# Feed-forward steps placed one by one, and an opening with one-pass statistics and skewed batches

**Profile.** The page is one execution under the profiler, slowest core; times in us unless marked ns, Lnnn a source line. Parts: engine busy times, 40 slices in busy tenths (PEclk is TensorE's granted clock), DMA queues, the critical chain, the costliest instruction groups (busy, mean ns, idle before and its releaser), DMA issues.

```text
span 1857.0 us, 79494 instructions
## 1 busy us (share of the span) xinstructions
PE 1609.6 (87%) x30084; PEld 1124.7 (61%) x30084; DVE 1502.3 (81%) x3369; ACT 1431.6 (77%) x5312; POOL 933.0 (50%) x1837
## 2 busy tenths in 40 slices
PE   2489899899898898998998998998988989989976
PEld 2366666666566566666666666665666666666653
DVE  6698987988888778879879888888788798798763
ACT  3377978878878778779788788787787797797871
POOL 1176555456455455455554564554564554545530
PEclk9699999999999999999999999999999999999998
DMA  3022222222222222212222221222222222222210
GB/s 105 23 58 58 59 58 55 53 64 64 60 54 63 55 51 68 72 48 61 59 51 65 71 60 49 52 63 64 62 61 58 49 51 62 61 49 51 52 45 24
DMA packets 203419, 106.27 MB, mean 57 GB/s; under 512 B 33830, under 2 KB 200100, under 8 KB 203044
## 3 DMA queue, kind: packets, MB, share of 16 engines
q1 hardware_dynamic: 203044, 101.19, 21.7%
HBM read 18.38 MB, written 1.05 MB: 10 GB/s over the span
## 4 chain that ended last, share of the span: by engine, by line
PE 47%; ACT 28%; DVE 14%; issue 10%; SPq 1%; DMA 0%; ACTq 0%; DVEq 0%; POOL 0%
ACT exps L735 12%; PE ps L1312 11%; PE ps L1327 9%; PE ps L1190 6%; PE ps L1221 4%; PE ps L1350 4%; ACT attn_T L774 3%; PE ps L1373 3%; PE ps L1268 3%; PE ps L1181 3%; DVE neg_max L930 2%; ACT v_tokens L749 2%; PE ps L1255 2%; ACT gate_sb L708 2%; DVE rotated L991 2%
## 5 line engine op out<-in xcount | busy, mean ns | idle before, releaser
L735 ACT ACTIVATE exps<-ps,neg_max 128x64 f32<-128x64 f32 x1536 | 466.7, 329 | 168.2 <-DVE neg_max L930 167.7
L573 POOL TENSOR_TENSOR rotated<-rotated,twice_inv_norm 128x512 f32<-128x512 f32 x384 | 400.2, 1043 | 28.6 <-POOL twice_inv_norm L549 1.3
L537 POOL TENSOR_TENSOR correction<-seed 128x16 f32<-128x16 f32 x192 | 41.3, 215 | 622.6 <-ACT seed L764 622.6
L735 ACT ACTIVATION_READ_ACCUMULATOR exps<-ps,neg_max 128x1 f32 x1536 | 339.0, 221 | 0.0
L558 POOL TENSOR_TENSOR probs<-exps,inv_sum 128x256 f32<-128x256 f32 x384 | 236.0, 614 | 136.7 <-DVE inv_sum L936 135.2
L953 DVE TENSOR_TENSOR sin_part<-ps,rot 128x256 f32<-128x256 f32 x768 | 287.3, 416 | 15.6 <-ACT squares L783 15.6
L1312 PE MATMUL ps<-wqkv_high,shifted_low 128*128 128x512 f32 x576 | 269.8, 468 | 11.2 <-DVE rotated L991 6.5
L962 DVE TENSOR_REDUCE norm<-squares 128x8 f32<-128x512 f32 x384 | 260.6, 679 | 15.5 <-ACT squares L783 14.6
L982 DVE TENSOR_TENSOR ps<-ps,rot 128x512 f32<-128x512 f32 x384 | 266.8, 695 | 3.0 <-issue 0.7
L1221 PE MATMUL ps<-q_buf,v_moved 64*64 64x32 f32 x9216 | 216.6, 220 | 59.4 <-ACT exps L735 39.9
L991 DVE TENSOR_TENSOR rotated<-ps,sin_part 128x512 f32<-128x512 f32 x384 | 261.5, 681 | 3.6
(11 more groups left out here) (162 smaller groups left out, 3084.8 us busy)
## 6 DMA issues: line engine op xcount, KB each, us to landing
v_moved<-v_tokens SPq DMA_DIRECT2D x768, 64.0 KB
v_moved<-v_tokens SPq DMA_DIRECT2D x764, 32.0 KB, 2.4
wqkv_raw<-in_L_ffn_Wqkv_dram SPq DMA_DIRECT2D x48, 192.0 KB, 2.7
wo_sb<-in_L_ffn_Wo_dram SPq DMA_DIRECT2D x6, 512.0 KB, 5.5
shifted<-stream SPq DMA_DIRECT2D x24, 128.0 KB
shifted<-stream SPq DMA_DIRECT2D x24, 127.8 KB
w_sb<-in_L_ffn_W_dram SPq DMA_DIRECT2D x6, 341.0 KB
out_dram<-x_tok SPq DMA_DIRECT2D x4, 256.0 KB, 2.5
```

What stands on the lines that cost most here:

```text
L573: pool.tensor_tensor(rotated[:, cs, :].rearrange("p (h d) -> p h d", h=8), rotated[:, cs, :].rearrange("p (h d) -> p h d", h=8), twice_inv ...
L735: last = act.activation(exps[:, s % 2, j, :], ps[:, scores_bank(s), j * KT:(j + 1) * KT], ACT.Exp, bias=neg_max[:, s % 2, j:j + 1], accum_ ...
```

**Old kernel.**

| what | value |
| --- | --- |
| median of 3 runs | 1857.65 us (1855.99 to 1859.38) |
| profiled execution, own time | 1858.77 us |
| its span | 1857.0 us |
| busy: TensorE (PE) | 1609.6 us, 87% |
| busy: VectorE (DVE) | 1502.3 us, 81% |
| busy: ScalarE (ACT) | 1431.6 us, 77% |
| busy: GpSimd (POOL) | 933.0 us, 50% |
| DMA | 106.27 MB, mean 57 GB/s |

**Computes.**

```python
def xattn(memory, query, seq_mask, b):                  # opening
    logits = einsum('bhqd,bhkd->bhqk', Q * depth ** -0.5, K) + b[0] + -1e30 * (1.0 - mask)
    return einsum('bhqk,bhkd->bhqd', softmax(logits), V)
def attn_layer(x, Wqkv, qs, ksc, Wo):
    q, k, v = split(x @ Wqkv)                           # q, k: l2norm per head, scale, rotary
    sim = where(mask, -max, einsum(q, keys of this and the previous window) * 8)
    return (softmax(sim) @ v) @ Wo
def ffn_layer(x, g, bln, W1, b1, W2, b2):
    a, gate = split((layernorm(x) * g + bln) @ W1 + b1)
    return a * gelu(gate) @ W2 + b2

x = x + tanh(g_xattn) * xattn(ctx, layernorm(x), mask, b)
y = layernorm(x)
for i in range(6):
    y = attn_layer(shift_tokens(y), ...) + y            # shift: half of the channels come from the token before
    y = ffn_layer(shift_tokens(y), ...) + y
x = x + tanh(g_ffn) * y
```

**Patch.** In the opening, x comes in four loads issued by ScalarE, and small loads change their order. The mean and variance come from `bn_stats` and `bn_aggr`; the inverse root is made from Ln, Exp and a refinement instead of Sqrt and a division. The mask enters the logits as a first matmul; the sums of the exponentials come from a matmul with `heads`, and the division follows the product. GpSimd builds `value_diag`. The batches are skewed against one another. In the turns, `feed_forward` and `norm_feed_forward` fall into single functions that keep their instructions (`output_product`, `mean`, `variance`, `second_product`; `square_centred`, `std_seed`) and are called at other places. The second half of the output product, the block input, mean, centring, variance, GELU and the first linear parts go one slot later. VectorE takes the maximum before the norm sums in even slots, and the inverse sums before the rotary sum; TensorE turns the probabilities before the projection in odd slots; GpSimd takes the probabilities before the first refinement.

```diff
+            load_pieces(0, 0, 0)
             load_wo(0)
             load_ff(0)
-            for first in range(0, PIECES, 2):
+            for first in range(2, PIECES, 2):
                 load_pieces(0, first, first)
-            sp.wait_ge(stream_ready, BATCHES)
...
             def odd_slot(it, nominal, u, s, K):
+                normed_probs(it, nominal, u, s, K)
                 inverse_norms(it, nominal, u, s, 0)
-                normed_probs(it, nominal, u, s, K)
...
         def _(act):
-            act.wait_ge(small_in, 16 * 4)
+            for b in range(BATCHES):
+                act.dma_start(x_tok[:, b * BLOCKS:(b + 1) * BLOCKS, :], x[b].rearrange("(t p) c -> p t c", p=P)
+                              ).then_inc(x_in[b], 16)
...
+            def std_seed_x(n, b):
+                act.wait_ge(moments_ready, BATCHES * n + b + 1)
+                act.activation(h_seed[:, b, :], h_moments[:, b, :, 1], ACT.Ln, bias=ln_eps[:, :]).then_inc(log_var_x_ready, 1)
+                act.wait_ge(log_var_x_ready, BATCHES * n + b + 1)
+                act.activation(h_seed[:, b, :], h_seed[:, b, :], ACT.Exp, scale=-0.5).then_inc(std_seed_x_ready, 1)
...
+            std_seed_x(0, 0)
+            std_seed_x(0, 1)
+            xT_out(0)
+            std_seed_x(0, 2)
+            xT_out(1)
+            std_seed_x(0, 3)
+            xT_out(2)
+            xT_out(3)
             split_pair(0)
+            exponents_x(0)
+            exponents_x(1)
+            expT_out(0)
+            exponents_x(2)
+            expT_out(1)
+            exponents_x(3)
             split_pair(1)
+            expT_out(2)
+            std_seed_x(1, 0)
             split_pair(2)
+            expT_out(3)
+            stream_out(0)
+            std_seed_x(1, 1)
             split_pair(3)
+            stream_out(1)
+            std_seed_x(1, 2)
+            stream_out(2)
+            std_seed_x(1, 3)
+            stream_out(3)
...
+            def gelu(t):
+                act.wait_ge(gate_kept, 3 * t + 3)
+                act.activation(gate_sb[:, :, :], gate_sb[:, :, :], ACT.Gelu).then_inc(gelu_ready, 1)
+                act.preload_act_table_set(TABLES)
...
+            def square_centred(t):
...
+            def std_seed(t):
...
+            def even_slot(it, nominal, u, s, K, t1, t2):
+                if t2 is not None and (u, s) == (1, 0):
+                    gelu(t2)
                 if s == 0:
                     next_tokens(it, nominal, u, s)
                 turned_probs(it, nominal, u, s, K)
+                if (u, s) == (2, 2) and nominal < TURNS - BATCHES:
+                    split_next(1, it)
                 if (u, s) == (2, 0) and nominal < TURNS - BATCHES:
                     split_next(0, it)
                 turned_chunk(it, nominal, u, s, K)
                 exponents(it, nominal, u, s, K)
                 values_out(it, nominal, u, s)
                 log_norms(it, nominal, u, s)
-                if (u, s) == (2, 2) and nominal < TURNS - BATCHES:
-                    split_next(1, it)
+                if t1 is not None and (u, s) == (3, 2):
+                    std_seed(t1)
                 square_chunk(it, nominal, u, s, K)
                 seed_norms(it, nominal, u, s)
-                norm_feed_forward(it, nominal, u, s)
-            def odd_slot(it, nominal, u, s, K):
+            def odd_slot(it, nominal, u, s, K, t1, t2):
                 turned_probs(it, nominal, u, s, K)
-                if (u, s) == (0, 3):
-                    gelu(it, nominal, u, s)
                 turned_chunk(it, nominal, u, s, K)
                 exponents(it, nominal, u, s, K)
                 outputs_out(it, nominal, u, s)
                 square_chunk(it, nominal, u, s, K)
-                norm_feed_forward(it, nominal, u, s)
+                if t1 is not None and (u, s) == (3, 1):
+                    square_centred(t1)
...
+            def moments(n, b):
+                if n == 0:
+                    dve.wait_ge(x_in[b], 16)
+                else:
+                    dve.wait_ge(residual_ready, b + 1)
+                for i in range(BLOCKS):
+                    last = dve.bn_stats(h_stats[:, b, i, :], tiles[b][:, i, :])
+                last.then_inc(stats_ready, 1)
+                dve.wait_ge(stats_ready, BATCHES * n + b + 1)
+                for i in range(BLOCKS):
+                    last = dve.bn_aggr(h_moments[:, b, i, :], h_stats[:, b, i, :])
+                last.then_inc(moments_ready, 1)
+            def normed_x(n, b):
+                done = BATCHES * n + b + 1
+                dve.wait_ge(std_seed_x_ready, done)
+                dve.scalar_tensor_tensor(h_inv_std[:, b, :], h_moments[:, b, :, 1], LN_EPS, h_seed[:, b, :], ALU.add,
+                                         ALU.mult).then_inc(var_x_seeded, 1)
+                dve.wait_ge(var_x_seeded, done)
+                dve.tensor_tensor(h_inv_std[:, b, :], h_inv_std[:, b, :], h_seed[:, b, :], ALU.mult
+                                  ).then_inc(var_x_reseeded, 1)
+                dve.wait_ge(var_x_reseeded, done)
+                dve.scalar_tensor_tensor(h_inv_std[:, b, :], h_inv_std[:, b, :], -3.0, h_seed[:, b, :], ALU.add,
+                                         ALU.mult).then_inc(inv_std_x_ready, 1)
+                dve.wait_ge(inv_std_x_ready, done)
+                for i in range(BLOCKS):
+                    last = dve.tensor_scalar(h_x[b][:, i, :], tiles[b][:, i, :], h_moments[:, b, i, 0:1],
+                                             h_inv_std[:, b, i:i + 1], ALU.subtract, ALU.mult)
+                last.then_inc(x_normed, 1)
+            def logits_maximum(b):
+                dve.wait_ge(logits_ready, b + 1)
+                logits = ps[:, 2 * b:2 * b + 2, :].rearrange("p a n -> p (a n)").rearrange("p (m k) -> p m k", k=XKEYS)
+                dve.tensor_reduce(h_red[:, b, :], logits, AX, ALU.max).then_inc(logits_max_ready, 1)
+                dve.wait_ge(logits_max_ready, b + 1)
+                dve.tensor_scalar(h_red[:, b, :], h_red[:, b, :], xbias4[:, 0:1], None, ALU.add
+                                  ).then_inc(logits_max_biased, 1)
+                dve.wait_ge(logits_max_biased, b + 1)
+                dve.scalar_tensor_tensor(h_logit[b].rearrange("p (m k) -> p m k", k=XKEYS), logits, xbias4[:, 0:1],
+                                         wide(h_red[:, b, :], rows32), ALU.add, ALU.subtract
+                                         ).then_inc(logits_less_max, 1)
+            def attended_scale(b):
+                dve.wait_ge(attended_ready, b + 1)
+                dve.reciprocal(h_inv[:, b, :], ps[:, 2 * b + 1, 0:BLOCKS * XHEADS]).then_inc(inv_sums_ready, 1)
+                dve.wait_ge(inv_sums_ready, b + 1)
+                dve.scalar_tensor_tensor(h_T[b].rearrange("p a (h d) -> p (a h) d", d=XDEPTH),
+                                         ps[:, 2 * b, :].rearrange("p (m d) -> p m d", d=XDEPTH), tanh_gates[:, 0:1],
+                                         wide(h_inv[:, b, :], [P, BLOCKS * XHEADS, XDEPTH]), ALU.mult, ALU.mult
+                                         ).then_inc(attended_scaled, 1)
...
             def even_slot(it, nominal, u, s, K, t1, t2):
-                norm_sums(it, nominal, u, s, K)
                 if t2 is not None and (u, s) == (0, 0):
                     normed_input(t2)
                 largest(it, nominal, u, s, K)
+                norm_sums(it, nominal, u, s, K)
+                if t2 is not None and (u, s) == (1, 0):
+                    hidden(t2, 0)
                 sine_products(it, nominal, u, s, K)
                 norm_floor(it, nominal, u, s, K)
+                if t2 is not None and (u, s) == (1, 0):
+                    hidden(t2, 1)
                 cosine_product(it, nominal, u, s, K)
-                if t2 is not None and (u, s) == (0, 2):
-                    gate(t2, 2)
                 if t2 is not None and (u, s) == (0, 0):
                     gate(t2, 0)
+                inverse_sums(it, nominal, u, s, K)
+                rotary_sum(it, nominal, u, s, K)
                 if t1 is not None and (u, s) == (3, 2):
                     inverse_std(t1, 0)
                 if t1 is not None and (u, s) == (3, 0):
-                    centre(t1)
-                rotary_sum(it, nominal, u, s, K)
+                    block_input(t1)
                 if t1 is not None and (u, s) == (3, 2):
                     inverse_std(t1, 1)
-                inverse_sums(it, nominal, u, s, K)
-                if t1 is not None and (u, s) == (3, 2):
-                    inverse_std(t1, 2)
                 if (nominal, u, s) == (TURNS + 1, 0, 2):
                     for b in range(BATCHES - 1):
                         tail(b)
+                if t1 is not None and (u, s) == (3, 2):
+                    inverse_std(t1, 2)
                 if t2 is not None and (u, s) == (2, 0):
                     block_output(t2)
...
                 sine_products(it, nominal, u, s, K)
```

(229 more changed lines are left out.)

197 lines of the change are left out of this document (36 added, 161 removed).

**Estimate beforehand.** The prediction took VectorE to bound the opening and saw TensorE waiting little in the turns, 4.4 us of 72 us. 1857.65 - 24 (opening) - 17 (turns) gave about 1816 us, range 1788 to 1838.

**Effect.** The edit saved 2.5% of the run time.

The kernel after takes 1809.55 us (median of 4 runs, 1807.32 to 1816.16) against 1856.9 us before: ratio 0.9749, 95% interval 0.9722 to 0.9776. The profiled execution has a span of 1805.5 us, 51.5 us less than before.

The account below looks back on a forecast made before the run.

Parts of the forecast that it names:

- the opening: Opening of the kernel, VectorE nearly alone on the chain of waits: estimated 24 us shorter.
- the turns: The 24 turns, where TensorE waits little: net gain of 0.7 us a turn, 17 us.
- VectorE starts on x: Opening: separate loads of x should start the normalisation some 8 us earlier.
- The passes from the logits to the residual: Opening: bias-and-scale pass, subtraction, exponential sums and division taken off VectorE, about 3.5 us a batch, 14 us in all.
- The normalisation: Opening: keeps about its VectorE time; new costs include semaphore steps of the inverse root, without a figure.
- The skew: Opening: the skewed order of the batches hides the transposes; no separate figure.
- TensorE's wait for the hidden product: Turns, before the next linear part: this 1.5 us wait should mostly go, as linear parts get other work between them.
- the earlier maximum: Turns: maximum ahead of the norm sums removes up to 0.69 us where that row stands on the chain.
- cost of the GELU: Turns: GELU and two table loads still block ScalarE about 4 us; VectorE's first hidden product waits in its own slot.
- The other side: Turns: GELU heading an even slot and later variance stall VectorE and ScalarE 1.3 us more per turn: 1865 us; slower, 0.05.

**Why the prediction held in sum, and which terms were off.**

The kernel went from 1856.9 us to 1809.55 us; 1816 us was forecast, as 24 us from the opening and 17 us from the turns.

- **The opening was put 24 us shorter; it is 19.4 us shorter** when the new opening runs alone in front of the old turns (1837.85 us against 1857.28 us). The direction was right: passes over the logits fall away, and VectorE starts on x 10.6 us earlier rather than 8 us. Two terms were mis-sized. The passes from the logits to the residual were to save 14 us of VectorE; its time there went from 28.6 to 18.3 us, 10.3 us less. The normalisation was to keep "about its VectorE time"; its eight passes over a batch took 22.0 us before and take 27.4 us (statistics 6.9, aggregation 3.0, root 5.0, scaling 12.4 us), 5.3 us more. Up to the first projection VectorE is thus busy for 48.7 us instead of 55.3 us, about 7 us less where 14 us were counted. The skew was also to hide the transposes; about 7.5 us of them still stand on the chain, against 9.4 us before, and TensorE has about 24.5 us of it against 21.3 us. On the late stretch (40 to 65 us) TensorE ran at a mean granted clock of 0.67, in short bursts between waits; that is not new, as the late stretch of the opening before (68 to 82 us) had 0.63.

- **The turns were put 0.7 us shorter each, 17 us in all; from the first block output to the last they are 27 us shorter in the trace,** and the kernel is 30.7 us shorter with the new turns alone behind the old opening (1826.57 us). An ordinary turn gains 2.2 us (72.0 to 69.8 us), three times the estimate. The forecast took 1.5 us for TensorE's wait for the hidden product (the product of the feed-forward's linear part with its gate) and up to 0.69 us for the earlier maximum, and set a cost of the GELU against them without a figure, 0.7 us net. The wait for the hidden product went nearly as forecast, from 31.0 us to 7.1 us in 21 turns. The mis-sized step is the cost set against it: VectorE's wait for the GELU did not grow but fell, from 13.1 us to 6.4 us in 21 turns. One gain was not counted at all: the weighted values' wait for the exponentials and the gap beside it went from 50.6 us to 33.7 us. Which order makes which gain can't be read off single rows, as neither half gives the turn's gain alone. Behind the new opening, the new attention order with the feed-forward in its old slots gains 5.9 us, the new slots with the old order 4.7 us, both together 28.3 us (1837.85 to 1809.55 us). An ordinary turn is TensorE's busy time plus its idle time:

| turn | length | PE busy | idle |
| --- | --- | --- | --- |
| before, 813.1 to 885.1 us | 72.0 | 65.17 | 6.8 |
| new order, old slots, 1075.5 to 1147.1 us | 71.6 | 65.21 | 6.4 |
| new slots, old order, 814.4 to 885.8 us | 71.4 | 66.29 | 5.1 |
| both, 784.5 to 854.3 us | 69.8 | 64.80 | 5.0 |

- The new slots take out the idle time, under either order; with the old order TensorE's work grows by 1.5 us beside the kernel with both, which takes most of the gain back. TensorE's clock is a part of that. With the old order a gap of 2.3 us before the scores is followed by a lower granted clock in 20 of 21 turns (0.73 over 6 us in one of them); with both changes the gap is 1.8 us, and in that trace the clock is 1.00 in every ordinary turn. But a stretch of a turn's length at 1.00 is busy for 65.71 us with the old order against 64.80 us with both, so some 0.9 us of the 1.5 us is not the clock, and its cause stays open. Nor is the length of the gap the whole cause of the lower clock; no run changed the gap alone. Behind the same gap of 1.8 us the clock fell in two turns when the weights' load was moved (71.2 us, 66.2 us of it busy) and in three ordinary turns behind the old opening. With the new order and the old slots, gaps of up to 2.0 us left it at 1.00. The Trainium skill ("TensorE: Matmul & The Clock Gate", section "What's actually happening") names two states of this clock, 1.2 GHz idle and 2.4 GHz busy. The traces agree: 0.50 and 1.00 are the levels seen, and 0.73 is the mean of a stretch that holds both.

- **A step was missing: SyncE's order of issue.** Once a layer it issues 13 loads of feed-forward weights (713.3 to 722.6 us) ahead of the token shift, and ScalarE waits for the shift. The kernel before waited about as long (20.5 us in five turns, 23.9 us after) and lost nothing: moving the load behind the shift there left 1858.75 us against 1858.88 us. The new slots of the feed-forward expose it: with the old slots and the new order ScalarE waits as long (22.6 us) and no turn is long, with the new slots and either order five turns are. In the kernel after the chain goes from the shift through ScalarE's exponentials to the block input, which now stands a slot later; that this step and no other of the feed-forward does it was not tried alone. Five turns became 21.5 us longer. Moving the load behind the shift in the new kernel took 17.7 us off, to 1791.89 us. So the change had about 65 us in it and gave a quarter back to a wait that had been hidden. The Trainium skill ("DMA: Bandwidth & Descriptors", section "Issuing engines are not separate DMA queues") says that starting a DMA usually takes a sequencer little time beside the DMA itself. For one transfer the trace agrees: the first of the shift is issued in 0.53 us and has landed after 2.6 us. What delays it is the sum of the 13 issues ahead of it, 9.3 us.

- The other side was that GELU and variance stall VectorE and ScalarE by 1.3 us more per turn. Of this only the variance came, and in part: TensorE's turn of the probabilities waits 16.5 us in 22 turns (0.75 us a turn) for a ScalarE copy, in an ordinary turn one behind the seed of the inverse deviation, and VectorE waits 12.5 us in 21 for that seed (0.6 us), both inside a turn that is 2.2 us shorter.

The main cause of the measured 47 us is thus two independent parts, 19 us of opening and 27 to 31 us of turns, and the second is what two reorderings give together, less a re-exposed wait. The sum came out close partly by luck: the opening was put too high, the turns too low, and the missed wait took back 17.7 us of what the turns gained.

**What to carry to other kernels.**

When steps leave the critical chain, look for waits that stood in its shade: a long wait of an engine that costs nothing in the trace of before is the first candidate for the new limit, and the queue that issues its transfer is worth reordering in the same change. Take the length of every repetition, not the mean: four of 69.8 us and one of 75 us tell of another cause than five of 71 us. Reorderings of one pipeline need not add up: here two that gave 5.9 us and 4.7 us alone gave 28.3 us together. So measure them together before dropping one that gains little by itself.

**What the runs showed of the hardware.**

A gap in TensorE's work can cost more than its length: after the late shift, 2.4 us of additional idle time in one turn came with 3.1 us of slower matmuls (granted clock 0.51 over 5.8 us). It need not: in another long turn (1558.4 to 1630.5 us) 2.0 us of additional idle time left the clock at 1.00 and the work at 65.1 us. The load of a 0.4 KB bias column mostly took SyncE 0.33 us to issue, but one of the six took 2.90 us in the kernel after, the longest single issue in that chain.
